# Later folding of half the frequency weights, and TensorE transposes with a shorter output pass at the end

**Profiler page.** One profiled execution on the slowest core, in us unless ns is written; L12 is line 12 of the kernel. 1 busy time (PEld: TensorE's weight loads), 2 busy tenths in 40 slices (PEclk: granted clock), 3 DMA queues, 4 the chain that ended last, 5 costly groups with the idle time before them and its releaser, 6 DMA issues.

```text
span 854.5 us, 12691 instructions; the slowest of 8 cores (844.3 to 854.5 us)
## 1 busy us (share of the span) xinstructions
PE 806.3 (94%) x3737; PEld 345.3 (40%) x3737; DVE 521.8 (61%) x478; ACT 580.7 (68%) x602; POOL 257.9 (30%) x375
## 2 busy tenths in 40 slices
PE   0899999987999999999999999999999999999985
PEld 0455444333444344334444444444444444444331
DVE  3253679999343356456666665766765667657574
ACT  3254000001899799899898988989888998988533
POOL 3244246441000022612222342223322223331343
PEclk9999999999999999999999999999999999999998
DMA  9675896774100000150201011110111011021033
GB/s 203 141 158 111 120 208 159 168 161 87 37 1 1 1 1 1 50 99 10 67 25 38 25 48 40 38 38 25 38 37 51 25 38 38 25 63 38 25 99 124
DMA packets 65095, 56.86 MB, mean 67 GB/s; under 512 B 52227, under 2 KB 54404, under 8 KB 64004
## 3 DMA queue, kind: packets, MB, share of 16 engines
q1 hardware_dynamic: 57888, 38.32, 17.6%
q0 software_dynamic: 5552, 8.78, 7.0%
q10 hardware_dynamic: 1590, 8.95, 3.3%
HBM read 43.85 MB, written 8.39 MB: 61 GB/s over the span
## 4 chain that ended last, share of the span: by engine, by line
PE 79%; DVE 13%; DMA 5%; issue 1%; POOL 1%; ACT 0%; DVEq 0%; POOLq 0%; ACTq 0%; SPq 0%
PE psA L663 28%; PE psB L682 26%; PE psB L730 6%; PE psB L702 5%; PE psB L594 5%; DVE hr L827 4%; PE psB L504 4%; DVE hr L830 4%; DVE rec L828 4%; DMA W<-wvt 3%; PE psA L594 2%; DMA U<-hr 2%; PE psB L734 1%; PE psA L611 1%; PE psB L506 1%
## 5 line engine op out<-in xcount | busy, mean ns | idle before, releaser
L1050 ACT ACTIVATE xs<-psA 128x1024 bf16<-128x1024 f32 x512 | 515.4, 1024 | 185.1 <-PE psA L663 171.5
L876 DVE RECIPROCAL rec<-psB 64x512 f32<-64x512 f32 x63 | 211.4, 3355 | 173.9 <-PE psB L682 173.2
L663 PE MATMUL psA<-hr,U 128*128 128x512 bf16 x1024 | 306.8, 381 | 2.6 <-DVE hr L830 2.1
L682 PE MATMUL psB<-xs,U 128*128 128x512 bf16 x1024 | 307.0, 382 | 2.3 <-DVE hr L830 2.3
L682 PEld LDWEIGHTS psB<-xs,U 128*128 128x128 bf16 x1024 | 100.2, 98 | 125.3 <-issue 6.4
L663 PEld LDWEIGHTS psA<-hr,U 128*128 128x128 bf16 x1024 | 90.1, 98 | 139.5 <-issue 56.4
L317 POOL TENSOR_SCALAR vv<-mv 128x1 f32<-128x1 f32 x60 | 14.9, 248 | 325.2 <-DVE mv L813 324.9
L594 PE MATMUL psB<-W,U 128*128 128x512 bf16 x432 | 98.2, 384 | 2.1 <-DVE hr L830 2.1
L594 PE MATMUL psA<-W,U 128*128 128x512 bf16 x336 | 75.0, 379 | 3.5 <-DVE hr L830 3.5
L365 POOL COPY hr<-U 64x512 bf16<-64x512 bf16 x64 | 39.3, 613 | 113.9 <-PE psA L663 104.8
L702 PE MATMUL psB<-W 128*128 128x512 bf16 x192 | 64.9, 379 | 0.0
(11 more groups left out here) (138 smaller groups left out, 578.5 us busy)
## 6 DMA issues: line engine op xcount, KB each, us to landing
xs<-x SPq DMA_DIRECT2D x32, 512.0 KB, 4.5
out<-x1g SPq DMA_DIRECT2D x15, 512.0 KB, 2.6
xs<-wrm ACTq DMA_DIRECT2D x4, 1024.0 KB, 6.1
xs<-wim ACTq DMA_DIRECT2D x4, 1024.0 KB, 5.4
W<-wvt POOLq DMA_DIRECT2D x2, 1024.0 KB, 25.7
W<-wkpt POOLq DMA_DIRECT2D x1, 2048.0 KB, 26.9
W<-wqpt POOLq DMA_DIRECT2D x1, 2048.0 KB, 20.5
W<-wot POOLq DMA_DIRECT2D x1, 2048.0 KB, 16.5
```

The lines of the kernel that those rows point to most:

```text
L663: ins = e.matmul(ps[:, 512 * k:512 * k + 512], U1[:, T * (h // 2) + 128 * kt:T * (h // 2) + 128 * kt + 128], qz[:, QG * (hc % NB):QG * (hc ...
L682: ins = e.matmul(pv, U2[:, o:o + 128], PT[:, 1024 * (i % NB) + 512 * k:1024 * (i % NB) + 512 * k + 512], start=(kt == 0), stop=(kt == NT - 1))
L876: e.reciprocal(rec[o:o + 64, :], pv[l:l + 64, :]).then_inc(v_rc, 1)
L1050: e.activation(slot(PT, i, NB), pss_of(i), AF.Exp, scale=0.125).then_inc(a_exp, 1)
```

**Timings so far.**

- time, median of 3 runs: 856.36 us (853.39 to 921.0)
- profiled execution, its own time: 856.05 us
- its span, slowest core: 854.5 us
- TensorE busy (matmul): 806.3 us, 94%
- ScalarE busy: 580.7 us, 68%
- VectorE busy: 521.8 us, 61%
- GpSimd busy: 257.9 us, 30%
- chain that ended last: PE 79%, DVE 13%, DMA 5%, issue 1%, POOL 1%
- exponentials, L1050, 128x1024 from PSUM to bf16: x512, mean 1024 ns
- TensorE transposes, L611, 128x128: x128, 11.2 us busy

**Computes.**

```python
x = x + layernorm(attention(layernorm(x), Wq, Wk, Wv, Wo))   # 16 heads of 64, rope on q and k, no mask
x = x + layernorm(ffn(layernorm(x)))
# layernorm without weights, eps 1e-5
def ffn(x):                                                  # W = w_freq_real + i w_freq_imag, 1024 x 1024
    return real(ifft(fft(x) @ W)) + bias
```

**Modification.** Four of the eight folds are taken out of the block before the heads and put behind the first heads; the loads of blocks 5 to 7 move to the sync engine's queue, behind the last rope transposes, and blocks 5 and 7 get another buffer. The last interleaved FFN tile is spread over 4 steps, not 6. At the end, the transposes of the normalized tiles by DMA become eight TensorE transposes and a ScalarE copy per tile. The output is one VectorE pass (scale, add) and then one ScalarE pass (shift); before, it was a ScalarE pass and a VectorE addition. The last tile goes in two halves, each with its own store. The tile ahead of the last group gets its shift from ScalarE and no longer from GpSimd.

```diff
+    wm_of = lambda b: xs[:, 0:2048] if b % 2 == 0 else xs[:, 2048:4096] if b < 4 else hr[:, 4096:8192].bitcast(F32)
+    psh2_of = lambda tc: ps_tail(LASTQ, tc)[:, 512:1024].bitcast(BF16)
# sync
+        for i in range(NB):
+            e.wait_ge(d_rT[i], 16 * (2 * NT // NB))
+        for b in range(5, 8):
+            e.wait_ge(g_fold, 4 + 2 * (4 if b == 5 else b - 1))
+            e.dma_start(out=wm_of(b), in_=wm_h[b % 2][:, 2048 * (b // 2):2048 * (b // 2) + 2048]).then_inc(d_wm[b % 2], 16)
...
-        for tc in range(TCQ):
-            e.wait_ge(a_h2, tc + 1)
-            e.dma_start(out=h2T_of(n + tc).rearrange("p (c t) -> p c t", t=128),
-                        in_=h2s_of(n + tc).rearrange("p (c j) -> p c j", j=128),
-                        transpose=True).then_inc(d_h2L[tc], 16)
-        for tc in range(TCQ):
-            e.wait_ge(v_last, tc + 1)
-            e.dma_start(out=out_t[n + tc], in_=x1l(n + tc)).then_inc(d_out[(n + tc) % NX], 16)
+        for k in range(TCQ):
+            e.wait_ge(a_out, k + 1)
+            e.dma_start(out=out_t[n + k - 1], in_=x1l(n + k - 1)).then_inc(d_out[(n + k - 1) % NX], 16)
+        for k in range(2):
+            e.wait_ge(a_out, TCQ + 1 + k)
+            e.dma_start(out=out_t[NT - 1][:, 512 * k:512 * k + 512],
+                        in_=x1l(NT - 1)[:, 512 * k:512 * k + 512]).then_inc(d_out[(NT - 1) % NX], 16)
# gpsimd
+            e.wait_ge(g_fold, 4 + 2 * (b + 1))       
...
+            if n == TCQ * LASTQ - 1:                 
+                last_shift(n)
+                return
...
-        for b in range(8):
+        for b in range(4):
             fold(b)
...
                 if qg == 0:
-                    if h in (8, 10, 11, 12):
+                    if h < 4:
+                        fold(4 + h)
+                    elif h in (8, 10, 11, 12):
# tensor
-                per = 12 if n < TCQ * LASTQ - 1 else 6
+                per = 12 if n < TCQ * LASTQ - 1 else 4
...
+        def last_h2T(tc):
+            e.wait_ge(a_h2, tc + 1)
+            for c in range(NC):
+                ins = e.transpose(psh2_of(tc)[:, 128 * c:128 * c + 128],
+                                  h2s_of(n + tc)[:, 128 * c:128 * c + 128], idb[:])
+            ins.then_inc(t_h2, 1)
+        last_h2T(0)
         for tc in range(TCQ):
             for m in range(18):
+                if m == 14 and tc + 1 < TCQ:
+                    last_h2T(tc + 1)
                 ffn_part(n + tc, m)
# vector
-            e.tensor_tensor(x1l(n + tc), x1l(n + tc), y4_of(tc), ALU.add).then_inc(v_last, 1)
+        def last_final(tc):
+            m = ln_of(4, n + tc)
+            e.wait_ge(g_rstd, m + 1)
+            for c in ((0, 1024),) if tc < TCQ - 1 else ((0, 512), (512, 1024)):
+                e.scalar_tensor_tensor(x1l(n + tc)[:, c[0]:c[1]], ps_tail(LASTQ, tc)[:, c[0]:c[1]], sl1(rstd, m),
+                                       x1l(n + tc)[:, c[0]:c[1]], ALU.mult, ALU.add).then_inc(v_last, 1)
...
-        last_sum(0)
-        last_stats4(2)
-        last_sum(1)
-        last_stats4(3)
-        last_sum(2); last_sum(3)
+        last_final(0); last_final(1)
+        last_stats4(2); last_stats4(3)
+        last_final(2); last_final(3)
# scalar
-        for b in range(8):
+        for b in range(5):
...
-                e.wait_ge(g_fold, 20)
+                e.wait_ge(g_fold, 12)
...
+        def out_shift(k, n, c=(0, 1024)):
+            x1 = x1l(n)[:, c[0]:c[1]]
+            e.activation(x1, x1, AF.Identity, bias=sl1(csum, n)).then_inc(a_out, 1)
+        e.wait_ge(v_fin, n)
+        e.wait_ge(g_c4, 1)
+        out_shift(0, n - 1)
         for tc in range(TCQ):
...
+            e.wait_ge(t_h2, tc + 1)
+            e.copy(h2T_of(n + tc), psh2_of(tc)).then_inc(a_h2T, 1)
-        for tc in range(TCQ):
-            e.wait_ge(g_c4, tc + 1)
-            e.activation(y4_of(tc), ps_tail(LASTQ, tc), AF.Identity, bias=sl1(csum, n + tc),
-                         scale=sl1(rstd, ln_of(4, n + tc))).then_inc(a_y4, 1)
+        for tc in range(TCQ - 1):
+            e.wait_ge(v_last, tc + 1)
+            e.wait_ge(g_c4, tc + 2)
+            out_shift(tc + 1, n + tc)
+        e.wait_ge(g_c4, TCQ + 1)
+        for k in range(2):
+            e.wait_ge(v_last, TCQ + k)
+            out_shift(TCQ + k, NT - 1, (512 * k, 512 * k + 512))
```

More of the change, by code:

```diff
@@ L129, in build @@
     d_h2T = [S("d_h2T0"), S("d_h2T1")]
-    d_h2L = [S(f"d_h2L{i}") for i in range(TCQ)]
     d_out = [S(f"d_out{i}") for i in range(NX)]
@@ L134, in build @@
     t_sc, t_pv, t_op, t_ff = S("t_sc"), S("t_pv"), S("t_op"), S("t_ff")
-    t_half = S("t_half")
+    t_half, t_h2 = S("t_half"), S("t_h2")
     v_pq = S("v_pq")
@@ L144, in build @@
     a_h, a_vev, a_exp = S("a_h"), S("a_vev"), S("a_exp")
-    a_sq, a_h2, a_y4 = S("a_sq"), S("a_h2"), S("a_y4")
+    a_sq, a_h2, a_h2T, a_out = S("a_sq"), S("a_h2"), S("a_h2T"), S("a_out")
     g_half, g_fold = S("g_half"), S("g_fold")
@@ L159, in build @@
     h2s, h2T = hr[:, 4096:6144], hr[:, 6144:8192]
-    Wm = [xs[:, 0:2048], xs[:, 2048:4096]]
+    wm_of = lambda b: xs[:, 0:2048] if b % 2 == 0 else xs[:, 2048:4096] if b < 4 else hr[:, 4096:8192].bitcast(F32)
     tabC, tabS = early[:, 1536:6144], W0[:, 4096:8192]
@@ L215, in build @@
     sl3 = lambda t, tc: t[:, tc:tc + 1]
-    y4_of = lambda tc: late[:, 4096 + 1024 * tc:5120 + 1024 * tc]
     ps_tail = lambda qg, tc: ps3 if qg < LASTQ else (ps0, ps1, ps2, ps3)[tc]
+    psh2_of = lambda tc: ps_tail(LASTQ, tc)[:, 512:1024].bitcast(BF16)
     def ln_of(which, n):
@@ L284, in _ @@
             to_h2T(n + 3)
-            store(n + 2); store(n + 3)
+            store(n + 2)
+            if qg < LASTQ - 1:
+                store(n + 3)
         n = TCQ * LASTQ
@@ L289, in _ @@
             e.dma_start(out=xr_of(N14 + i), in_=x_t[N14 + i]).then_inc(d_xl[i], 16)
-        for tc in range(TCQ):
-            e.wait_ge(a_h2, tc + 1)
-            e.dma_start(out=h2T_of(n + tc).rearrange("p (c t) -> p c t", t=128),
-                        in_=h2s_of(n + tc).rearrange("p (c j) -> p c j", j=128),
-                        transpose=True).then_inc(d_h2L[tc], 16)
-        for tc in range(TCQ):
-            e.wait_ge(v_last, tc + 1)
-            e.dma_start(out=out_t[n + tc], in_=x1l(n + tc)).then_inc(d_out[(n + tc) % NX], 16)
+        for k in range(TCQ):
[5 more added lines that the diff above has]
+                        in_=x1l(NT - 1)[:, 512 * k:512 * k + 512]).then_inc(d_out[(NT - 1) % NX], 16)
         for i in range(NX):
-            e.wait_ge(d_out[i], 16 * ((NT - 1 - i) // NX + 1))
+            e.wait_ge(d_out[i], 16 * ((NT - 1 - i) // NX + 1 + (i == (NT - 1) % NX)))
     @blk.gpsimd
@@ L344, in fold @@
         def fold(b):
-            db, w, blk_w = b // 2, b % 2, Wm[b % 2]
+            db, w, blk_w = b // 2, b % 2, wm_of(b)
             e.wait_ge(d_wm[w], 16 * (db + 1))
@@ L381, in after_oproj, with last_shift @@
             e.wait_ge(g_h2, n + 1)
+        def last_shift(n):
+            e.wait_ge(g_nmr, ln_of(4, n) + 1)
+            e.tensor_tensor(sl1(csum, n), sl1(nmr, ln_of(2, n)), sl1(nmr, ln_of(4, n)), ALU.add).then_inc(g_c4, 1)
         def after_ffn(n):
@@ L461, in _ @@
                         after_ffn(n + 3)
-        def last_shift(n):
-            e.wait_ge(g_nmr, ln_of(4, n) + 1)
-            e.tensor_tensor(sl1(csum, n), sl1(nmr, ln_of(2, n)), sl1(nmr, ln_of(4, n)), ALU.add).then_inc(g_c4, 1)
         n = TCQ * LASTQ
@@ L716, in ffn_part @@
                 else:
-                    e.wait_ge(d_h2L[tc], 16)
+                    e.wait_ge(a_h2T, tc + 1)
                 if n == 0:
@@ L725, in ffn_part @@
                     e.wait_ge(v_x1, n + 2)
-                else:
-                    e.wait_ge(v_x1, n + 1)
             half = ps[:, 512 * ng:512 * ng + 512]
@@ L961, in last_stats4 @@
             ln_stats(ln_of(4, n + tc), ps_tail(LASTQ, tc), halves=((t_half, tc + 1), (t_ff, n + tc + 1)))
-        def last_sum(tc):
-            e.wait_ge(a_y4, tc + 1)
-            e.tensor_tensor(x1l(n + tc), x1l(n + tc), y4_of(tc), ALU.add).then_inc(v_last, 1)
+        def last_final(tc):
[4 more added lines that the diff above has]
+                                       x1l(n + tc)[:, c[0]:c[1]], ALU.mult, ALU.add).then_inc(v_last, 1)
         normalize_last(0); normalize_last(1)
@@ L1012, in _ @@
         e.dma_start(out=Wo1, in_=wo1_h[1][:]).then_inc(d_wedge[1], 16)
-        for b in range(8):
+        for b in range(5):
             e.wait_ge(g_fold, 4 if b < 2 else 4 + 2 * (b - 1))
             e.wait_ge(v_rope, 3 * b + 2)
-            e.dma_start(out=Wm[b % 2], in_=wm_h[b % 2][:, 2048 * (b // 2):2048 * (b // 2) + 2048]).then_inc(d_wm[b % 2], 16)
+            e.dma_start(out=wm_of(b), in_=wm_h[b % 2][:, 2048 * (b // 2):2048 * (b // 2) + 2048]).then_inc(d_wm[b % 2], 16)
         def m_out(k):
```

**Predicted.** VectorE's rope passes were taken to bound the K and Q projections, TensorE the heads, and a serial round the last FFN tiles. -5.5 - 2 + 5.3 - 1.2 = -3.4 from about 855 gave 851.5 us, range 845.5 to 857.

**Effect.** Change in run time: -0.46%.

The changed kernel takes 851.86 us (median of 20 runs) beside 856.23 us for the kernel before on the same chip: ratio 0.9954, 95% interval 0.9942 to 0.9966. In the profiled executions the slowest core's span went from 854.5 to 848.8 us, the mean span of the eight cores from 850.3 to 845.3. Both medians count a few slow executions (one of 20 before, 921 us; three of 20 after, 906 to 986 us, at a lower clock); the ratio is of the fast ones alone.

What follows compares the result with a forecast made beforehand.

Steps and rivals of the forecast that it cites:

- The meeting of folds and rope: K and Q projections: VectorE's third rope pass takes 0.69 us alone, 2.52 when it meets a GpSimd fold, 1.83 more.
- three meetings of 1.8 to 2.1 us: Q projection: folds 5 to 7 wait for scores and no longer meet rope's third pass; about -5.5 us.
- 1.8 for block 4: Q projection: fold 4 waits only for the first Q tiles, so it still runs during Q; a meeting costs 1.83 us.
- Nothing paid back behind the heads: Heads: TensorE sets the pace; pieces needing the moved folds come some 10 us after them, so no cost there.
- The sooner normalization: End: last interleaved FFN tile finishes two steps sooner, last normalization starts sooner, TensorE's 1.89 us wait goes; -2 us.
- The round of 5.8 us between the last FFN tiles: End: copy 1.0, square 1.3, GpSimd 1.55, scaling 1.24, transposes and hand-offs 0.7: 5.8 us, above 4.3 of matmuls.
- The whole term, +5.3: Last FFN tiles: first starts 1.6 us later, three rounds cost 1.5 more each, less 0.8 of DMA waits; +5.3 us.
- The output in fewer passes: Program end: last pass in halves, half the work behind the last rstd, smaller last store; gives back 1.2 us.
- The feared way to slower: End: new gaps drop TensorE's clock; two FFN tiles at half rate add 8 us, 859.5; slower by over 2%: 0.02.

**Why the prediction was right, and where its terms were not.**

The forecast was 851.5 us: 5.5 us less ahead of the heads, where folds no longer hold up rope, 2 less from a sooner last normalization, 5.3 more for the new transposes and 1.2 less for the output. Measured was 851.86 (ratio 0.9954). The main cause of the outcome: the folds that no longer run beside the Q projection shorten the path by 5.9 us up to the first head (Q 56.9 to 52.9, the start of the heads 7.0 to 5.0, means of the cores), and the changed end gives nothing to that (+0.8 us in the same profiles). With the folds moved alone the kernel took 852.03 us, ratio 0.9965; with the end changed alone 854.69 us, 0.9995.

- **The meeting of folds and rope was the right mechanism.** VectorE's rope addition takes 0.69 us alone and up to 2.89 us when GpSimd is adding at the same time, while rope's two passes that read PSUM stay at 1.2 us beside the same folds. Its time above 0.69 us, summed over Q, fell from 4.8 to 0.8 us in the mean of the cores, which is the whole of Q's 3.9. Three rounds of GpSimd additions on idle memory, without any load, brought back 1.5 us of Q; the same additions with a short one first, so that the long one was under way when the rope addition came, brought back 3.6. The amount of GpSimd's work is the same in both, so it is not a shared rate: what has started runs to its end, and the other waits. The Trainium skill, SBUF — State Buffer, "Who interferes with whom", says just that: a VectorE instruction with two SBUF inputs contends with a GpSimd instruction that reads SBUF, through an exclusive lock held for the whole instruction, and one with at most one SBUF input, outside the 2-port modes, does not. The trace agrees (0.69 to 2.89 us, and 1.2 us unmoved).
- **Its size was too large: 5.5 us forecast, 3.9 measured.** The step was to take "three meetings of 1.8 to 2.1 us" from one core. That was the slowest, whose rope additions lost 6.0 us in Q; over the cores it was 3.2 to 6.2 and 4.8 in the mean, since a fold meets an addition when its load happens to land so. After, 0.8 us is still lost, 0.6 to block 4 and 0.2 to a GpSimd copy; the forecast had left 1.8 for block 4.
- **TensorE's clock at the start of the heads was not in the sum: -2.0 us.** Before, 5.1 to 6.1 us passed on TensorE between its last projection and the first values matmul, with three pairs of score matmuls in them, and the first heads ran partly at 1.2 GHz on all eight cores. After, rope ends sooner and it was 2.4 to 4.8 us; the clock stayed at 2.4 GHz on seven cores. With the added GpSimd work it was 5.1 to 5.7 us and the clock fell on all eight again. But part of the 2.0 us is the luck of this profile: in three other kernels with the same code up to the heads (the folds moved alone, the DMA transposes put back, the square put ahead of the copy) the clock fell on five, four and six cores at 2.4 to 4.8 us, and the stretch was 1.1 to 1.3 us shorter than before. So the forecast of 5.5 us ahead of the heads was met by 3.9 + 2.0 here and by 4.7 to 5.3 in those three: two errors that offset each other.
- **Nothing paid back behind the heads: right as far as is shown.** TensorE waits 0.1 to 0.3 us in all before the pieces that use the folds, before and after. The heads took 585.6 us before and 586.0 after, and 586.3 to 586.8 in those three kernels; the cores of one profile lie further apart than that.
- **The sooner normalization: -2 forecast, -1.9 measured.** With the last interleaved FFN tile in 4 steps, not 6, VectorE starts the last head's normalization 0.4 us behind the last values matmul, not 2.3.
- **The round of 5.8 us between the last FFN tiles came as forecast** (818.99, 824.81, 830.59, 836.37). ScalarE copies a transposed tile before it squares the next, and copy, square, GpSimd's small steps, scaling and transposes stand in a row. With DMA transposes put back the kernel took 847.24 us, ratio 0.9896, tiles 4.3 us apart; with the square ahead of the copy 848.53 us, 0.9921, tiles 5.1 apart. The whole term, +5.3 in the forecast, holds on its own footing: from the slowest core before to the slowest after, both with a low clock in the last projection, the stretch to the end of the FFN went from 35.2 to 40.6 us, +5.4. At the full clock it went from 34.4 to 38.9, +4.5. The mean rose by only 4.1 because that low clock was there on six cores before, on one of them in an FFN tile too, and on three after, which the change does not explain: with the end changed alone it was there on seven, and the mean rose by 4.9. The Trainium skill, VectorE: DVE Perf Modes, "The three transpose paths", gives 390 ns for a TensorE transpose of 128x128 and 1309 ns by DMA; by that alone TensorE's would win. Here eight took 0.61 us but needed 1.01 us of ScalarE and a place in its order, and the measurement decides: DMA was the faster way.
- **The output in fewer passes: -1.2 forecast, -1.4 measured.** That stretch stayed at 8.1 us when the DMA transposes came back, so the two are independent.
- **The feared way to slower** was a low clock in the last FFN tiles, from the new gaps. On the slowest core the 24 projection matmuls ahead of them took 7.03 us as before, behind a 2.85 us wait; on a core at the full clock they took 5.34 behind the same wait, so the wait alone does not decide it. The FFN tiles themselves ran at full speed. On none of the 40 cores profiled with TensorE transposes did a last FFN tile run slow; with DMA transposes one did on nine of 24.

That the median came within 0.4 us of the forecast is better than its terms deserve: a saving in Q put too high, a clock gain that was not foreseen, and an end that was cheaper in the mean than on the core it was worked out from.

**What to carry to other kernels.**

When VectorE bounds a stretch, look at the same instruction's shortest and longest times and at what GpSimd runs under the long ones: such additions belong in a stretch where VectorE has no instruction with two SBUF inputs on the path. Price such a meeting from several cores, not from the slowest, because it depends on chance. At an end with nothing to hide behind, write down the order in which one engine serves each tile: a copy put ahead of the next tile's first step cost 0.7 us a tile.

**What the runs showed that was not expected.**

- The same GpSimd additions, released at the same rope tile, cost Q 1.5 or 3.6 us by nothing but their order within a round: a rope addition that starts in the gap between two of them keeps its 0.69 us, and one that comes while the long one runs waits for its end.
- A wait of TensorE that is shortened by one or two us can be worth as much again, but not every time: the granted clock of the 16 us around the start of the heads was 0.77 and 0.81 before and 1.00 and 1.00 after on one core, and the stretch fell by 2.0 us in the mean; in three other kernels with the same code up to there it fell by 1.1 to 1.3.
- The same unchanged stretch of the end took 35.4 us in one kernel and 37.0 in another that differs only 600 us earlier, since on six of its cores one FFN tile ran slow; on one of them eight matmuls took 3.23 us in place of 1.89 behind a 1.84 us wait. Gains of a few us ahead of such a stretch cannot be read off the total alone; the cuts by stretch were needed.
